# Mixture-of-experts gates: GpSimd's gather with 128 indices in place of the sync engine's broadcast

### What is the reference?

```python
def ffn(x, w_gate, w_g, w_u, w_d):              # 8 experts of 176 hidden units, the best 2 per token
    scores = x @ w_gate
    topk_scores, topk_idx = jax.lax.top_k(scores, 2)
    topk_probs = softmax(topk_scores)
    gating = sum(one_hot(topk_idx, 8) * topk_probs[..., None], axis=-2)
    hidden = silu(einsum('bsd,edm->ebsm', x, w_g)) * einsum('bsd,edm->ebsm', x, w_u)
    expert_out = einsum('ebsm,emd->ebsd', hidden, w_d)
    return einsum('bse,ebsd->bsd', gating, expert_out)

def retention(x, Wq, Wv, Wg, Wo, beta, ln_gamma, ln_beta):
    state = scan(x @ Wv.T, sigmoid(beta))        # state[t] = sigmoid(beta) * state[t-1] + v[t]
    y = layernorm((x @ Wq.T) * state) * ln_gamma + ln_beta
    return (y * silu(x @ Wg.T)) @ Wo.T

x = x + 0.5 * ffn(layernorm(x))
x = x + retention(layernorm(x))
x = x + 0.5 * ffn(layernorm(x))
```

### What was edited?

The sync engine still stores the gates to DRAM, but it no longer loads them. GpSimd builds the number of each partition once, VectorE shifts it right by 4 bits into the expert of that partition, and in each of 15 units GpSimd issues an indirect DMA, with one index per partition, ahead of its multiply of the last block. It waits for the store first. Before its store the sync engine waits for the last gather, where it waited for the last broadcast. The first unit's gates, which ScalarE writes, get a semaphore of their own. GpSimd's 16 units are written out one by one; the other engines keep the loop.

```diff
+        row_number = sb("row_number", [P, 1], U32)
+        expert_of_row = sb("expert_of_row", [P, 1], U32)
...
+        def run_slots_unrolled(slot):
+            slot(n=0, odd=0, prep=1)
+            slot(n=1, odd=1, prep=2, done=0)
+            for i in range(4):
+                slot(n=2 * i + 2, odd=0, prep=i + 3, attn=i, done=i + 2 if i else 1)
+                slot(n=2 * i + 3, odd=1, prep=i, left=i, done=i - 1 if i else 2)
+            slot(n=10, odd=0, prep=7, attn=4, done=6)
+            slot(n=11, odd=1, prep=4, attn=5, left=4, done=3)
+            slot(n=12, odd=0, prep=5, attn=6, left=5, done=7)
+            slot(n=13, odd=1, prep=6, attn=7, left=6, done=4)
+            slot(n=14, odd=0, prep=7, left=7, done=5)
+            slot(n=15, odd=1, done=6)
...
         @block.sync
...
             for unit in range(1, UNITS):
                 sp.wait_ge(gates_copied, unit)
-                sp.wait_ge(gates_done, GATES_DONE * unit)
+                wait(sp, gates_done, GATES_DONE * (unit - 1))
                 sp.dma_start(gates_dram.rearrange("e (t q) -> (e t) q", t=TILES),
                              gates_row[:]).then_inc(gates_stored, 16)
-                sp.wait_ge(gates_stored, 16 * unit)
-                wait(sp, gated_done, BLOCKS * (unit - 1))
-                sp.dma_start(gates[unit % 2][:], gates_dram.unsqueeze(1).broadcast_to(
-                    [EXPERTS, PER_EXPERT, TOKENS])).then_inc(gates_done, GATES_DONE)
...
         @block.gpsimd
...
+            nc.gpsimd.iota(row_number[:], [[0, 1]], base=0, channel_multiplier=1).then_inc(row_number_ready, 1)
             pool.wait_ge(consts_ready, 1)
+            pool.wait_ge(expert_of_row_ready, 1)
...
+                    if b == BLOCKS - 1 and prep is not None:
+                        pool.wait_ge(gates_stored, 16 * (n + 1))
+                        wait(pool, gated_done, BLOCKS * n)
+                        nc.gpsimd.indirect_dma_start(
+                            out=gates[1 - odd][:], out_offset=None, in_=gates_dram[:, :],
+                            in_offset=bass.IndirectOffsetOnAxis(ap=expert_of_row[:, 0:1], axis=0)).then_inc(
+                                gates_done, GATES_DONE)
                     if b == 0:
-                        pool.wait_ge(gates_done, GATES_DONE * (n + 1))
+                        if n == 0:
+                            pool.wait_ge(first_gates_done, 1)
+                        else:
+                            pool.wait_ge(gates_done, GATES_DONE * n)
...
-            run_slots(pool, slot)
+            run_slots_unrolled(slot)
...
         @block.vector
...
+            dve.wait_ge(row_number_ready, 1)
+            nc.vector.tensor_scalar(expert_of_row[:], row_number[:], 4, None,
+                                    ALU.logical_shift_right).then_inc(expert_of_row_ready, 1)
             dve.wait_ge(x0_loaded, 16)
```

More of the change, by code:

```diff
@@ L260, in macaron_kernel @@
         consts_ready = sem("consts_ready")
+        row_number_ready = sem("row_number_ready")
+        expert_of_row_ready = sem("expert_of_row_ready")
         router_hi_ready = sem("router_hi_ready")
@@ L314, in macaron_kernel @@
         gates_done = sem("gates_done")
+        first_gates_done = sem("first_gates_done")
         attn_bn_done = sem("attn_bn_done")
@@ L524, in first_gates_copy @@
                 act.wait_ge(gates_t_ready, 1)
-                nc.scalar.activation(gates[0][:], prep_ps[:], ACT.Copy).then_inc(gates_done, GATES_DONE)
+                nc.scalar.activation(gates[0][:], prep_ps[:], ACT.Copy).then_inc(first_gates_done, 1)
             def gates_copy(p):
@@ L843, in prep_transpose @@
                 if p_is(p, 1):
-                    pe.wait_ge(gates_done, GATES_DONE)
+                    pe.wait_ge(first_gates_done, 1)
                 elif not p_is(p, 0):
```

### What did one profiled run look like?

How to read it: one execution, slowest core, us unless ns; L and a number is a source line. 1 busy time by engine, 2 the same in 40 slices (tenths; PEclk the granted TensorE clock), 3 DMA queues, 4 the chain that set the end, 5 groups by cost and what they waited for, 6 DMA issues and landing times.

```text
span 488.8 us, 7686 instructions
## 1 busy us (share of the span) xinstructions
PE 458.8 (94%) x2125; PEld 366.7 (75%) x2125; DVE 422.4 (86%) x1187; ACT 302.4 (62%) x608; POOL 356.1 (73%) x281
## 2 busy tenths in 40 slices
PE   5989999899998999989998999989989989899996
PEld 5768788688786877867886788767868768688884
DVE  3999899888998899978999789998988998888964
ACT  6555667556675656736576565766746757646553
POOL 3487877768787778858778687785866866768773
PEclk9799999899999999989999999999989999899999
DMA  8400000000000001000010001000010000010100
GB/s 256 115 1 23 1 23 2 2 22 1 23 0 23 0 1 43 0 23 0 6 38 0 23 0 44 2 2 23 1 46 0 1 25 0 3 44 3 44 23 21
DMA packets 14626, 11.11 MB, mean 23 GB/s; under 512 B 1320, under 2 KB 12552, under 8 KB 14600
## 3 DMA queue, kind: packets, MB, share of 16 engines
q1 hardware_dynamic: 14312, 10.80, 7.6%
q10 hardware_dynamic: 288, 0.00, 0.0%
HBM read 8.46 MB, written 2.34 MB: 22 GB/s over the span
## 4 chain that ended last, share of the span: by engine, by line
PE 61%; DVE 29%; issue 5%; DMA 1%; ACT 1%; POOL 1%; DVEq 0%; SPq 0%; ACTq 0%
DVE hidden_lo L714 7%; PE gate_ps L827 6%; PE up_ps L829 6%; PE gate_ps L829 6%; PE up_ps L828 6%; PE up_ps L827 6%; PE gate_ps L828 6%; PE down_ps L827 6%; PE down_ps L829 6%; PE down_ps L828 6%; DVE hidden L788 6%; DVE state L752 2%; DVE top_sum L685 2%; DVE z_lo L769 2%; DVE top_prob L689 2%
## 5 line engine op out<-in xcount | busy, mean ns | idle before, releaser
L477 POOL TENSOR_TENSOR hidden<-hidden,gates 128x512 f32<-128x512 f32 x176 | 284.7, 1627 | 99.2 <-DVE hidden L788 93.2
L599 ACT ACTIVATE silu<-gate_ps 128x512 f32<-128x512 f32 x176 | 105.1, 597 | 106.2 <-PE gate_ps L829 103.4
L788 DVE TENSOR_TENSOR hidden<-up_ps,silu 128x512 f32<-128x512 f32 x176 | 120.7, 686 | 33.5 <-PE up_ps L829 25.1
L714 DVE TENSOR_TENSOR hidden_lo<-hidden,hidden_hi 128x512 fp32r<-128x512 f32 x176 | 143.5, 816 | 0.2
L540 ACT ACTIVATE hidden_hi<-hidden 128x512 fp32r<-128x512 f32 x176 | 110.1, 626 | 3.7 <-POOL hidden L477 2.9
L827 PE MATMUL gate_ps<-xt_hi,gate_hi 128*128 128x512 f32 x176 | 77.7, 441 | 0.0
L827 PE MATMUL down_ps<-hidden_hi,down_hi 128*128 128x512 f32 x176 | 71.1, 404 | 3.1 <-DVE down_lo L708 2.3
L829 PE MATMUL up_ps<-xt_hi,up_lo 128*128 128x512 f32 x176 | 70.9, 403 | 0.0
L829 PE MATMUL gate_ps<-xt_hi,gate_lo 128*128 128x512 f32 x176 | 70.8, 402 | 0.0
L828 PE MATMUL up_ps<-xt_lo,up_hi 128*128 128x512 f32 x176 | 70.8, 402 | 0.0
L827 PE MATMUL up_ps<-xt_hi,up_hi 128*128 128x512 f32 x176 | 70.6, 401 | 0.0
(11 more groups left out here) (129 smaller groups left out, 628.7 us busy)
## 6 DMA issues: line engine op xcount, KB each, us to landing
gates<-gates_dram SPq DMA_DIRECT2D x15, 256.0 KB
x<-in_L_attn_x_dram SPq DMA_DIRECT2D x8, 256.0 KB, 6.9
out_dram<-x SPq DMA_DIRECT2D x7, 256.0 KB, 4.0
gate_raw<-in_L_ffn_w_g_dram SPq DMA_DIRECT2D x1, 704.0 KB, 6.0
up_raw<-in_L_ffn_w_u_dram SPq DMA_DIRECT2D x1, 704.0 KB, 7.5
down_raw<-in_L_ffn_w_d_dram SPq DMA_DIRECT2D x1, 704.0 KB, 8.7
out_dram<-x SPq DMA_DIRECT2D x2, 128.0 KB, 1.9
gates_dram<-gates_row SPq DMA_DIRECT2D x15, 16.0 KB, 1.4
```

The costliest lines, as they stand in the source:

```text
L477: nc.gpsimd.tensor_tensor(hidden[:, b, :], hidden[:, b, :], gates[odd][:], ALU.mult).then_inc(gated_done, 1)
L599: nc.scalar.activation(silu[:, (odd + b) % 2, :], gate_ps[(odd + b) % 2][:], ACT.Silu).then_inc(silu_done, 1)
L714: nc.vector.tensor_tensor(hidden_lo[:, b, :], hidden[:, b, :], hidden_hi[:, b, :].bitcast(F32), ALU.subtract).then_inc(hidden_lo_done, 1)
L788: nc.vector.tensor_tensor(hidden[:, b, :], up_ps[(odd + b) % 2][:], silu[:, (odd + b) % 2, :], ALU.mult).then_inc(product_done, 1)
```

### What were the times without the change?

| | |
|---|---|
| time, median of two runs | 491.22 us |
| span of the profiled execution | 488.8 us |
| TensorE (PE) busy | 458.8 us (94%) |
| VectorE (DVE) busy | 422.4 us (86%) |
| GpSimd (POOL) busy | 356.1 us (73%), 281 instructions |
| ScalarE (ACT) busy | 302.4 us (62%) |
| chain that ended last | PE 61%, DVE 29%, issue 5%, DMA 1%, ACT 1%, POOL 1% |

### Faster or slower?

The edit cost 1.2% of the run time.

The changed kernel took 496.83 us (median of two runs, 496.70 and 496.96) against 491.22 us: 1.0115 times the time before, with an interval of 1.0085 to 1.0144, or 5.6 us more. The spans of the two profiled executions are 494.9 and 488.8 us, 6.1 us apart.

The account below looks back on a forecast made before the run. The prediction took TensorE, busy 94% of the span, to set the pace. It added 7 us for eight units beginning with a retention scale to 491.2 us, giving 498 us, range 490 to 511.

Parts of the forecast that it names:

- The issue's price, taken as 1.3 us: GpSimd's issue of each gather: assumed 1.3 us, since sync engine issues take 0.60 us and GpSimd's multiply 1.7 us.
- the Trainium skill's 1 us to first byte: DMA start: the skill puts the first byte at about 1 us from GpSimd, 0.6 us from the sync engine.
- 1.3 less 0.41 us of idling, 0.9 us a unit: Odd unit ends, before the retention layer norm's scale: issue less GpSimd's idling puts about 0.9 us on the path.
- Eight units begin with such a scale: 7 us.: Retention layer norm's scale on GpSimd: eight units begin with one and lose 7 us in total.
- Even units: idling holds the issue, and the lag hides the late data: Even unit ends: 0.40 and 1.23 us of GpSimd idling hold 1.3 us; a two-block lag hides late data.
- The 3.0 us to landing: Gather's data: expected to land some 3.0 us after an issue, from 41.6 us over 14 waits.
- The unrolled program is off the path: GpSimd's written-out units: save a few loop turns on GpSimd, off the path; no size given.
- The strongest way to no slowdown: GpSimd's idle 99 us swallow the issues because TensorE catches up within each unit; time stays at 491 us.
- GpSimd's 99 us of idling: GpSimd's idle time before its 176 gate multiplies: 99 us, some 0.56 us of slack in each block.

### Why was the prediction right, and where its sum was not?

The prediction was 498 us, slower, and the measured time is 496.83 us. Its mechanism holds: a gather's issue takes its time out of GpSimd's program, and where the scale of a retention's layer norm stands right behind it, nearly 0.9 us a unit is lost. That the sum came within 1.2 us is in part luck, for a term that was too large and one that was missing partly cancelled. The units of 512 tokens are numbered 0 to 15 here; retention runs in 2, 4, 6, 8 and 10 to 13.

- **The main cause.** A gather's issue holds GpSimd between two multiplies, and in five units this lands on the chain that sets the pace: last multiply of the unit, then the scale of the retention's layer norm on GpSimd, ScalarE's normalisation, TensorE's transposes. Each of the five units that have retention and follow a unit without it lost 0.84 to 0.86 us between its second and third SiLU, 4.2 us of the 5.6. That it is the held engine and not the DMA was shown by a memset in the gather's place, with the gates still broadcast by the sync engine: 494.32 us against 491.08 (1.0057, 1.0035 to 1.0079), with 0.58 to 0.61 us lost in each of the same five units. The memset holds GpSimd for 1.26 us and the gather for 1.52; the 0.26 us between them is the difference in the loss.
- **The issue's price, taken as 1.3 us between the sync engine's 0.60 and a multiply's 1.7.** The gather took 1.32 us, with 0.17 us ahead of it. No row gave 1.3, so the hit is a lucky choice within wide bounds. The prediction also set the Trainium skill's 1 us to first byte beside it (DMA: Bandwidth & Descriptors, Specifications). That names another quantity, and the trace shows none like it: GpSimd is held 1.52 us and the data land 3.7 us after the issue.
- **1.3 less 0.41 us of idling, 0.9 us a unit.** The size was right, at 0.85, but by other parts. At the end of unit 7 GpSimd is held for 1.52 us. Of these, 0.42 us come back because the last multiply runs in 1.29 us, where it took 1.71 as the third of three (5.08 us, less 3.37 for two), and 0.24 us come from idling (0.42 us between the last multiply and the scale became 0.18). That leaves 0.86.
- **"Eight units begin with such a scale: 7 us." This is the term that failed.** It counted every unit with retention. Three of the eight follow a unit that has retention too, and lost 0.01 us or less, because there the gather falls into idle time; five were left, 4.2 us instead of 7.
- **The missing term.** The first gather cost another 1.26 us in unit 1, and with gathers in the even units alone it was there again (1.21 us) and the kernel took 493.2 us against 490.91 (1.0038). It passes through VectorE, which splits each block's result. The split that meets this gather took 1.18 us before, 2.42 in the changed kernel and 2.38 with even gathers alone (lines below). With the memset it took 0.67 us and unit 1 grew by 0.21; with the broadcast issued as late as the gather it took 1.15 and unit 1 grew by 0.01. A second operation of VectorE then met the multiplies that the late data had postponed: in the changed kernel its small operation for the next layer norm (1.21 us in place of 0.17), with even gathers alone the next split (1.70 in place of 1.25). Neither the memset's hold alone nor late data alone did it; the two together without a gather were not run. What share each has, and why the gather delays that split and the memset does not, stays open. 4.2 and 1.3 make 5.5 us.
- **A small term that nobody counted.** Units 3, 5, 7 and 9 grew by 0.10 to 0.12 us each, 0.4 us in all. Most of it is not the issue: with gathers at the ends of odd units alone, where none stands ahead of these units, they still grew by 0.07 to 0.09, and unit 1 by 0.10. The three kernels with gathers share this growth and, beside the gathers, the change's two new one-column tiles, which stand ahead of most others; whether the moved addresses are the cause was not tried.
- **Even units: idling holds the issue, and the lag hides the late data.** Right in the outcome. The prediction read its rows one multiply too early: the multiply at 274.69 us, which it took for the first of the next unit, is the last of its own, so only the 1.23 us of idling before it lie where the gather goes. The held 1.52 us exceed them by 0.29, and the last multiply, 0.28 us shorter, makes up for it. The 3.0 us to landing were the broadcast's and the gather took 3.7; the prediction's sum also came to 3.7, by 0.7 us that it did not explain. Data for which GpSimd waited 1.09 us at the end of one even unit cost the next unit no more than 0.12 us, and a broadcast issued as late as the gather left the time at 491.6 us against 491.08.
- **The unrolled program is off the path.** Right: alone it took 491.58 us against 490.91 (0.9988 to 1.0034).
- **The strongest way to no slowdown, that TensorE catches up within each unit.** It does so, to within 0.12 us, at the nine other gathers, but not where three multiplies run back to back and the next thing on GpSimd is a scale that ScalarE waits for. GpSimd's 99 us of idling were an average; behind the five odd units only 0.41 us of it stood in the right place.

VectorE around the first gather, timeline of the kernel before, of the changed kernel and of the kernel with even gathers alone (start us, us):

```profile
44.31 1.18 DVE L714 TENSOR_TENSOR hidden_lo<-hidden,hidden_hi 128x512 fp32r<-128x512 f32 x1
...
46.35 1.25 DVE L714 TENSOR_TENSOR hidden_lo<-hidden,hidden_hi 128x512 fp32r<-128x512 f32 x1
...
48.85 0.17 DVE L643 TENSOR_SCALAR prep_ve<-prep_mv 128x4 f32<-128x4 f32 x1
```

```profile
44.42 2.42 DVE L558 TENSOR_TENSOR hidden_lo<-hidden,hidden_hi 128x512 fp32r<-128x512 f32 x1
...
49.28 1.21 DVE L496 TENSOR_SCALAR prep_ve<-prep_mv 128x4 f32<-128x4 f32 x1
```

```profile
46.05 2.38 DVE L570 TENSOR_TENSOR hidden_lo<-hidden,hidden_hi 128x512 fp32r<-128x512 f32 x1
...
48.96 1.70 DVE L570 TENSOR_TENSOR hidden_lo<-hidden,hidden_hi 128x512 fp32r<-128x512 f32 x1
...
51.90 0.17 DVE L508 TENSOR_SCALAR prep_ve<-prep_mv 128x4 f32<-128x4 f32 x1
```

On the chain of the main cause VectorE was caught in the same place as GpSimd. The timeline of VectorE in the kernel after, at the end of unit 7:

```profile
248.70 1.05 DVE L496 TENSOR_SCALAR attn_ve<-attn_mv 128x4 f32<-128x4 f32 x1
249.66 0.16 DVE L497 TENSOR_SCALAR attn_nm<-attn_mv 128x4 f32<-128x4 f32 x1
```

Its first operation, which took 0.17 us before, now meets the postponed multiply of GpSimd (248.42 to 249.71) and ends at 249.75, with it. The Trainium skill, SBUF — State Buffer, Who interferes with whom, says that a `tensor_scalar` of VectorE in a two-port mode and a GpSimd operation share one pair of ports, and that the second to start waits for the whole of the first; the trace agrees with the wait, 1.05 us in place of 0.17, and does not show the mode. By itself this hold could account for the loss as well, but GpSimd too was only free at 249.71 for the scale that began at 249.89. Both wait for the same multiply, so at most 0.18 us a unit could be VectorE's alone. No run separated the two.

### What carries over to other kernels?

Before moving an issue onto a compute engine, find what stands right behind it in that engine's program, unit by unit: here nine of fifteen places cost 0.12 us or less, five cost 0.85 us each, and one 1.26. The idle time of an engine counts only between the new work and the next thing that another engine waits for. When a filler is put in to test a cost, allocate its tile behind all others, or the addresses change as well; the same holds for the tiles of a change itself.

### What was not expected of the hardware?

A tile of 6,000 bytes in each partition, allocated ahead of most others for a memset, shortened the 512-column matmuls' step from 232.6 to some 229 ns (mean of the start-to-start times under 0.3 us), which hid a real cost of 3 us: that kernel took 490.85 us against 490.91, and with the same tile at the end, where the step was 232.7 ns, 494.32 us against 491.08. In the changed kernel, whose two one-column tiles stand ahead of most others too, the step was 233.4 ns, and 233.5 in both kernels with half of the gathers. Which tiles matter was not tried.

TensorE's clock also moves single units by about 1 us: unit 12, in which it fell only in the kernel after, grew by 0.97 us. In each retention unit TensorE idles about 2 us (1.98 in unit 6) before it transposes the gates, and in four of the eight units the granted clock then fell to the lower of its two levels, 1.2 GHz. Windows of the kernel before, unit 6 and its neighbour unit 8, and then the middle of the slow stretch (columns as PE, PEld, DVE, ACT, POOL busy us, then PEclk, DMA share and GB/s):

```profile
210.30:214.30 4.00, 4.00 (x12) 3.19 (x12) 1.96 (x4) 1.90 (x4) 1.92 (x2) 0.59 0.10 34
269.30:273.30 4.00, 4.00 (x19) 3.25 (x18) 3.21 (x5) 2.86 (x6) 3.19 (x2) 1.00 0.11 28
...
211.00:213.00 2.00, 2.00 (x7) 1.52 (x6) 0.22 (x1) 1.09 (x3) 1.35 (x1) 0.50 0.03 8
```

In the kernel before it fell in units 2, 6, 11 and 13, in the kernel after in 4, 10, 12 and 13. That is four of eight in both, so between these two executions the clock makes no clear difference; the other two behind the medians were not profiled.
